# A chunked linear-attention layer with a dense and a routed MLP: the chunk-end decay moves from the states to the keys, a late attention piece moves into the third dense unit, and the routing regions are computed in a column

## The chip, the cores and the metric

One core of one Trainium2 chip runs the whole program. The metric is the device time of one execution in microseconds (us). Differences under about 0.5% (some 4.5 us here) can't be told from no change. The engines are PE (TensorE, the matmuls), ACT (ScalarE), DVE (VectorE), POOL (GpSimd) and SP (which issues DMAs); each works through its own list of instructions in order and waits on semaphores.

## The reference

The input of 4096 tokens of width 256 is layer-normalised. One branch is gated linear attention (4 heads, chunks of 64 tokens, state carried from chunk to chunk within each sequence of 1024 tokens) followed by a dense SiLU MLP. The other branch is a mixture of 8 experts (top 2). Both are added to the input. The core of the attention, cut to what matters:

```python
b = cumsum(g, axis=chunk)                 # g: log decay per token and key column
qe = q * exp(b) * scale
A = tril(qe @ (k * exp(-b)).T)            # within a chunk
o_intra = A @ v
# scan over chunks, state S of 32 x 64 per head
o_inter = qe @ S
kd = k * exp(b_last - b)
S = S * exp(b_last)[:, None] + kd.T @ v
```

## The kernel before

**Attention, 32 tiles.** A tile is 128 tokens, two chunks. The functions named `body(h, q, i)`, one for each engine, are software-pipelined over five tiles: in body i, tile i is loaded and normalised, tile i-1 transposed, tile `a` = i-2 projected to queries, keys, values and gates, tile `b` = i-3 goes through the chunk attention and the state update, tile `c` = i-4 is normalised by head and projected out, and `d` = i-5 gets its second norm. Bodies 0 to 7 are written out, 8 to 31 run in a hardware loop of eight bodies a turn (three turns), 32 to 36 are written out again and are interleaved with the first dense units.

In one body, PE does in this order: the transposition of the keys of tile b (`kt`, L1365), 24 small matmuls for q, k, decay and router of tile a (`qk`, L1342 to L1344), scores (`a`, L1388) and state sums (`m`, L1394) of tile b, the transposition of the normalised input (L1401), the six wide matmuls for values and gates of tile a (`vg`), the transposition of the gated output of tile c (L1415), the output of tile b (`o`, L1424 and L1428), and the output projection of tile c (`wo`).

ACT copies the transposed keys from PSUM (`ken`, L747), then squares x2 of tile d (`sq2`, L750), takes the absolute value of the decay projection (`au`, L757), then exponentials and logarithms, the copy of the values (`v_sb`, L776), the exponentials `eb` and `enb` of the summed decay, and the square of the output (`sq`, L797).

DVE does the rest, among it x2 (L992) and the states. `ke` holds k * exp(-b), so the sums M that PE makes are not yet decayed to the chunk's end; `tst` is the state before its last decay, and the true states are `sts[0] = tst * fac` and `sts[1] = tst * eb[last]` (L1017, L1047), beside two updates of `tst` (L1033, L1055) and `fac` (L1061), the decay at the tile's end or zero at the start of a sequence. POOL does four kinds of elementwise work a body: `rhp`, `og`, `qbd` and others.

**Dense and routed MLP.** `step(h, q, i)` works on units of 256 tokens: PE transposes unit i, runs the up projections of unit i-1 in three groups n = 0, 1, 2 and the down projection of unit i-2. DVE forms `hid` for each group (L1266); group 2 of a unit may start only when `hid` of group 0 has been read out of its banks. Between these, DVE and ACT convert the weights of the experts, and DVE does the routing: `pick`, `places`, `probabilities`, and at the end of step 4 `regions`, which finds for each of 71 tiles of sorted tokens its expert (`etab`). All 128 partitions compute the same 71 x 8 comparisons.

The first part of body 35 (sums of squares, `rh`, `x2`, `og1`, `s2e` on DVE; `sq2` and `n_sb` on ACT) stands between steps 1 and 2 on DVE and ACT, while PE has its part of it inside step 2, ahead of the down projection.

Of the kernel before, what the change touches and what calls it, by code (L numbers as in the profile page):

```python
# [13 lines left out]
P = 128  # L14
U = 4
# [44 lines left out]
def program(nc, x, wqk, wvg, wgk1t, wgk2, bgk2, gnw, anw, mnw, fnw, wr, wo, wup, wdn, out):  # L60
# [35 lines left out]
    with ExitStack() as ctx:  # L96
# [24 lines left out]
        cmp = sb("cmp", [P, MT, E])  # L121
# [105 lines left out]
        tst = over("tst", [P, dv])  # L227
        fac = over("fac", [P, 1])
        sts = over("sts", [P, 2, dv])
# [52 lines left out]
        iota_j = over("iota_j", [P, MT])  # L282
        rj = over("rj", [P, MT])
        sj = over("sj", [P, MT])
        bj = over("bj", [P, MT])
# [203 lines left out]
        def _(pool):  # L489
# [6 lines left out]
            g.memset(tst[:], 0.0).then_inc(sem("cst"), 1)  # L496
# [35 lines left out]
            g.iota(iota_j[:], pattern=[[P, MT]], base=0, channel_multiplier=0, allow_small_or_imprecise_dtypes=True).then_inc(sem("cst"), 1)  # L532
# [180 lines left out]
        def _(act):  # L713
# [23 lines left out]
            def body(h, q, i, part=None):  # L737
# [13 lines left out]
                if A:  # L751
# [5 lines left out]
                    s.activation(au[:], bank[1][:, 0:P], ACT.Abs, bias=bgk[:], scale=ew3[:, 0:1]).then_inc(sem("au_ready"), 1)  # L757
                    act.wait_ge(sem("au_ready"), a.i + 1)
# [29 lines left out]
                if A:  # L788
                    act.wait_ge(sem("bs_ready"), a.i + 1)
                    wait(act, sem("st_steps"), 5 * (a.i - 1))  # L790
# [33 lines left out]
            def step(h, q, i):  # L824
# [34 lines left out]
                if 0 <= i - 1 < NU:  # L859
# [6 lines left out]
                    for n in range(3):  # L866
# [36 lines left out]
            body((NT + 3) // U, 3, NT + 3, 0)  # L903
# [10 lines left out]
        def _(dve):  # L914
# [52 lines left out]
            def body(h, q, i, part=None):  # L967
# [44 lines left out]
                if B:  # L1012

                    n = sem("st_steps")
                    wait(dve, sem("o_done"), b.i)
                    wait(dve, n, 5 * b.i)
                    v.tensor_scalar(sts[:, 0, :], tst[:], fac[:], None, ALU.mult).then_inc(n, 1)  # L1017
# [13 lines left out]
                if B:  # L1031
                    dve.wait_ge(n, 5 * b.i + 1)
                    v.scalar_tensor_tensor(tst[:], tst[:], fac[:], bank[4][:, 0:dv], ALU.mult, ALU.add).then_inc(n, 1)  # L1033
# [11 lines left out]
                if B:  # L1045
                    dve.wait_ge(n, 5 * b.i + 2)
                    v.tensor_scalar(sts[:, 1, :], tst[:], eb[:, bp, CH - 1:CH], None, ALU.mult).then_inc(n, 1)  # L1047
# [4 lines left out]
                if B:  # L1052

                    dve.wait_ge(n, 5 * b.i + 3)
                    v.scalar_tensor_tensor(tst[:], tst[:], eb[:, bp, CH - 1:CH], bank[3][:, NH * CH:NH * CH + dv], ALU.mult, ALU.add).then_inc(n, 1)  # L1055
# [4 lines left out]
                if B:  # L1060
                    v.tensor_tensor(fac[:], eb[:, bp, P - 1:P], keep[:, bass.ds(b.i + 1, 1)], ALU.mult).then_inc(n, 1)  # L1061
# [20 lines left out]
                if A:  # L1082

                    dve.wait_ge(sem("eb_ready"), a.i + 1)
                    wait(dve, sem("qbd_ready"), a.i - 1)
                    v.scalar_tensor_tensor(qe[:, ap, :], bank[1][:, P:2 * P], qsc[:], eb[:, ap, :], ALU.mult, ALU.mult).then_inc(sem("qe_ready"), 1)
# [119 lines left out]
            def regions():  # L1206

                link(v.tensor_tensor(cmp[:], rep(iota_j[:], 2, E), rep(qend[:], 1, MT), ALU.is_ge))
                link(v.tensor_reduce(rj[:], cmp[:], AX, ALU.add))
                link(v.tensor_tensor(cmp[:], rep(iota_j[:], 2, E), rep(rend[:], 1, MT), ALU.is_ge))  # L1210
# [4 lines left out]
                link(v.tensor_scalar(rj[:], rj[:], float(E - 1), 1.0, ALU.min, ALU.add))  # L1215
                v.tensor_copy(etab[:], rj[:]).then_inc(sem("etab_ready"), 1)
# [16 lines left out]
            def step(h, q, i):  # L1233
# [23 lines left out]
                if 0 <= i - 1 < NU:  # L1257
                    w = P * tiles(i - 1)
                    for n in range(3):
# [31 lines left out]
                        if i == 2 and n == 0:  # L1291
                            pick(sc2, m2, oh2)
# [31 lines left out]
            body((NT + 3) // U, 3, NT + 3, 0)  # L1324
            dve.wait_ge(sem("ex_ready"), 1)
            link(v.scalar_tensor_tensor(sc2[:], oh1[:], -3.0e38, scores[:], ALU.mult, ALU.add))
            link(v.tensor_reduce(m2[:], sc2[:], AX, ALU.max))
# [9 lines left out]
        def _(pe):  # L1337
# [17 lines left out]
            def body(h, q, i, part=None):  # L1355
# [5 lines left out]
                if B:  # L1361
# [18 lines left out]
                if B:  # L1380

                    pe.wait_ge(sem("qbd_ready"), b.i + 1)
# [34 lines left out]
                if B:  # L1417
                    pe.wait_ge(sem("st_steps"), 5 * b.i + 3)
                    pe.wait_ge(sem("at_ready"), b.i + 1)
                    wait(pe, sem("og1_ready"), b.i)  # L1420
                    for c_ in range(2):
                        t_ = slice(c_ * CH, (c_ + 1) * CH)
                        for n in range(NH):
                            m.matmul(bank[5][t_, n * dv:(n + 1) * dv], qbd[:, bp, n, t_], sts[:, c_, :], start=n == 0, stop=False, skip_group_check=True)  # L1424
# [189 lines left out]
```

## Time and profile before

| | |
|---|---|
| median of 3 runs | 911.25 us (908.29 to 913.69) |
| the profiled execution's own time | 908.54 us |
| its span (first to last instruction) | 906.8 us |
| mean granted clock of PE | 0.976 of full speed |
| busy: PE / DVE / ACT / POOL | 92% / 69% / 59% / 57% |

The busy shares are means over stages with different limits. The attention fills about the first 270 us; the dense and routed units the rest.

### The profile page before, as it was taken

Reading aid. Unit: us, or ns where it says so; the run is one execution under the profiler, and the core shown is the slowest. Engines: PE = TensorE matmul, PEld = TensorE weight load, DVE = VectorE, ACT = ScalarE, POOL = GpSimd, SP = SyncE. Lnnn points to the kernel's source line nnn. Section 1 sums busy time; section 2 is a strip of 40 time slices with the busy share of each in tenths; the row PEclk is TensorE's granted clock in tenths of the full one; section 3 lists DMA queues with packets and bytes.
Section 4 is the critical chain, followed back from the end, with each engine's and each line's share of the span. In section 5 each row is a group of like instructions: output and inputs, shape, how many; then the busy total and the mean of one; then the engine's idle time right before and its main releaser. Section 6 shows DMA issues by size and latency. Waiting matters only on the chain.

```text
span 906.8 us, 27156 instructions
## 1 busy us (share of the span) xinstructions
PE 831.4 (92%) x8679; PEld 701.2 (77%) x8680; DVE 627.8 (69%) x1577; ACT 536.6 (59%) x1190; POOL 517.4 (57%) x660
## 2 busy tenths in 40 slices
PE   2788999989978698999998999999999999999995
PEld 1456766767647586999997888888888888888995
DVE  4899989989886799999996444444444444445783
ACT  2567878878755464666666555455555555555663
POOL 3356767867641148787716355555555555554663
PEclk9899999999997899999999999999999999999998
DMA  6042222224310416555432222222222222222310
GB/s 190 30 134 73 83 79 76 70 70 131 118 42 25 146 25 159 146 146 135 132 54 59 44 48 45 46 44 43 45 46 46 46 46 46 46 46 37 49 33 4
DMA packets 55040, 65.38 MB, mean 72 GB/s; under 512 B 9632, under 2 KB 50112, under 8 KB 54960
## 3 DMA queue, kind: packets, MB, share of 16 engines
q0 software_dynamic: 20064, 22.05, 15.2%
q1 hardware_dynamic: 34192, 41.54, 14.3%
q8 instruction: 42, 0.69, 0.3%
q10 hardware_dynamic: 704, 0.79, 0.3%
q14 instruction: 38, 0.31, 0.1%
HBM read 38.91 MB, written 26.35 MB: 72 GB/s over the span
## 4 chain that ended last, share of the span: by engine, by line
PE 60%; issue 15%; POOL 12%; DVE 8%; ACT 2%; DMA 1%; POOLq 0%; SPq 0%; DVEq 0%; ACTq 0%
PE bank L1342 18%; PE bank L1343 18%; PE bank L1344 18%; POOL rhp L544 3%; PE bank L1500 3%; POOL qbd L576 2%; POOL og L554 2%; POOL xs L571 2%; DVE hid L1266 1%; PE bank L1557 1%; PE bank L1556 1%; POOL b_sb L560 1%; DVE pm L919 1%; DVE hT_l L1244 1%; DMA fnw_sb<-in_fnw 1%
## 5 line engine op out<-in xcount | busy, mean ns | idle before, releaser
L1342 PE MATMUL bank<-xT_h,wall 128*128 128x256 f16 x1034 | 283.5, 274 | 10.2 <-DVE hid L1266 10.2
L1344 PE MATMUL bank<-xT_h,wall 128*128 128x256 f16 x1034 | 283.6, 274 | 0.0
L1343 PE MATMUL bank<-xT_l,wall 128*128 128x256 f16 x1034 | 283.5, 274 | 0.0
L1266 DVE SCALAR_TENSOR_TENSOR hid<-bank,usc,sg 128x512 f32<-128x512 f32 (+1 forms) x120 | 82.9, 691 | 131.4 <-PE bank L1344 93.2
L1342 PE MATMUL bank<-wall,hT_h 128*128 (+1 forms) x515 | 141.0, 274 | 0.5 <-DVE hT_h L1248 0.5
L1343 PE MATMUL bank<-wall,hT_h 128*128 (+1 forms) x515 | 140.9, 274 | 0.0
L1344 PE MATMUL bank<-wall,hT_l 128*128 (+1 forms) x515 | 140.8, 273 | 0.0
L681 POOL DMA_INDIRECT out_x<-yo,ids x71 | 113.4, 1597 | 32.6 <-issue 30.9
L1342 PEld LDWEIGHTS bank<-xT_h,wall 128*128 (+1 forms) x1034 | 101.8, 98 | 22.6 <-DVE hid L1266 11.1
L835 ACT ACTIVATE hT_h<-hid 128x512 f16<-128x512 f32 (+1 forms) x168 | 99.4, 592 | 28.0 <-DVE hid L1266 26.7
L1343 PEld LDWEIGHTS bank<-xT_l,wall 128*128 (+1 forms) x1034 | 101.8, 98 | 12.3
L1344 PEld LDWEIGHTS bank<-xT_h,wall 128*128 (+1 forms) x1034 | 101.7, 98 | 12.3
L872 ACT ACTIVATE sg<-bank,usc 128x512 f32<-128x512 f32 (+1 forms) x80 | 51.2, 640 | 79.5 <-PE bank L1344 76.0
L1255 DVE SCALAR_TENSOR_TENSOR xT_l<-bank,xT_h 128x512 f16<-128x512 f32 (+1 forms) x56 | 36.3, 649 | 80.1 <-ACT xT_h L858 79.5
L649 POOL DMA_INDIRECT xg<-rows,idg x71 | 78.0, 1098 | 23.5 <-issue 22.6
L692 POOL DMA_INDIRECT meta<-pairs,slot_i x64 | 72.3, 1129 | 19.5 <-issue 19.5
L646 POOL COPY usc<-ext 128x2 f32 x40 | 16.7, 419 | 114.2 <-DVE hid L1266 113.5
L1244 DVE TENSOR_TENSOR hT_l<-hid,hT_h 128x512 f16<-128x512 f32 (+1 forms) x112 | 71.5, 638 | 0.0
L852 ACT ACTIVATE yo<-bank,ysc 128x256 f32<-128x256 f32 x71 | 30.3, 471 | 64.0 <-PE bank L1557 64.0
L544 POOL TENSOR_TENSOR rhp<-rh,half 128x4 f32<-128x4 f32 x32 | 32.5, 1016 | 48.5 <-DVE rh L986 48.4
L1342 PEld LDWEIGHTS bank<-wall,hT_h 128*128 128x128 f16 x515 | 50.7, 98 | 6.8 <-issue 0.7
L1344 PEld LDWEIGHTS bank<-wall,hT_l 128*128 128x128 f16 x515 | 50.6, 98 | 6.0
(267 smaller groups left out, 2149.2 us busy)
## 6 DMA issues: line engine op xcount, KB each, us to landing
stage_u<-in_wup SPq DMA_DIRECT2D x9, 1408.0 KB, 6.5
stage_d<-in_wdn SPq DMA_DIRECT2D x9, 512.0 KB
xin<-in_x SPq DMA_DIRECT2D x32, 128.0 KB, 2.1
rows<-xr SPq DMA_DIRECT2D x32, 128.0 KB, 1.9
rows<-n_sb SPq DMA_DIRECT2D x32, 128.0 KB, 1.7
out_x<-b_sb SPq DMA_DIRECT2D x32, 128.0 KB, 1.8
xg<-rows SPq DMA_DIRECT2D x16, 256.0 KB
out_x<-yo POOLq DMA_DIRECT2D x16, 256.0 KB, 4.5
```

Source lines behind the costliest of these rows:

```text
L544: g.tensor_tensor(rhp[:], rh[:], half[:], ALU.pow).then_inc(sem("rhp_ready"), 1)
L649: g.indirect_dma_start(out=xg[:, x_.q, a, :], out_offset=None, in_=rows, in_offset=bass.IndirectOffsetOnAxis(ap=idg[:, x_.q, a:a + 1], axi ...
L681: g.indirect_dma_start(out=out, out_offset=bass.IndirectOffsetOnAxis(ap=ids[:, w.q, a:a + 1], axis=0), in_=yo[:, w.q, a, :], in_offset=Non ...
L692: g.indirect_dma_start(out=meta, out_offset=bass.IndirectOffsetOnAxis(ap=slot_i[:, m_, k:k + 1], axis=0), in_=pairs[:, m_, k, :], in_offse ...
L835: s.activation(hT_h[:, m_.q, 2 * n:2 * n + 2, 0:w], hid[:, g_, 0:2 * w].rearrange("p (c n) -> p c n", c=2), ACT.Copy).then_inc(sem("hth_re ...
L872: s.activation(sg[:, g_, 0:2 * w], gb[:, 0:2 * w], ACT.Silu, scale=gs_).then_inc(sem("sg_ready"), 1)
L1244: v.tensor_tensor(hT_l[:, m_.q, 2 * n:2 * n + 2, 0:w], hid[:, g_, 0:2 * w].rearrange("p (c n) -> p c n", c=2), hT_h[:, m_.q, 2 * n:2 * n + ...
L1255: v.scalar_tensor_tensor(xT_l[:, q, :, 0:w], bank[0][:, 0:2 * w].rearrange("p (k n) -> p k n", k=KD), XS, xT_h[:, q, :, 0:w], ALU.mult, AL ...
L1266: v.scalar_tensor_tensor(hid[:, g_, 0:2 * w], vb[:, 0:2 * w], vs, sg[:, g_, 0:2 * w], ALU.mult, ALU.mult).then_inc(sem("h_ready"), 1)
L1342: m.matmul(outp, hi, whi, start=first, stop=False, skip_group_check=True)
L1343: m.matmul(outp, hi, wlo, start=False, stop=False, skip_group_check=True)
L1344: return m.matmul(outp, lo, whi, start=False, stop=last, skip_group_check=True)
```

## The change

1. **Decay on the keys.** ACT scales the 64 columns of each chunk of `ke` by the decay at that chunk's end (`eb[last]`, and `fac` for the second chunk) into a new tile `kd`; PE transposes `kd` in place of `ke`. The state sums then come out decayed, and DVE needs two instructions for the states (`s1` and the next `s0`) in place of four. `fac` is computed a body earlier, ahead of `qe`. The scores still use `ke`.
2. **Order in the body.** The transposition follows the 24 small matmuls on PE, and the copy `ken` follows `au` on ACT.
3. **The first part of body 35** on DVE and ACT, with the routing's second maximum, now stands inside step 2, after group 0.
4. **Regions in a column.** Each partition computes one of the 71 region numbers with eight columns; a matmul against the identity spreads the column over all partitions into PSUM, and DVE copies it into `etab`. The column work stands at group 0 of step 4, the matmul after group 1, the copy after group 2.

```diff
@@ ACT, body
                 if B:
-                    act.wait_ge(sem("kt_done"), b.i + 1)
-                    wait(act, sem("m_done"), b.i - 1)
-                    s.activation(ken[:, bp, :], bank[4][:, P:2 * P], ACT.Copy).then_inc(sem("ken_ready"), 1)
+                    act.wait_ge(sem("ke_ready"), b.i + 1)
+                    act.wait_ge(sem("fac_ready"), b.i + 1)
+                    wait(act, sem("kt_done"), b.i)
+                    s.activation(kd[:, 0:CH], ke[:, bp, 0:CH], ACT.Copy, scale=eb[:, bp, CH - 1:CH]).then_inc(sem("kd_ready"), 1)
+                    s.activation(kd[:, CH:P], ke[:, bp, CH:P], ACT.Copy, scale=fac[:, bp:bp + 1]).then_inc(sem("kd_ready"), 1)
...
                     s.activation(au[:], bank[1][:, 0:P], ACT.Abs, bias=bgk[:], scale=ew3[:, 0:1]).then_inc(sem("au_ready"), 1)
+                if B:
+                    act.wait_ge(sem("kt_done"), b.i + 1)
+                    wait(act, sem("m_done"), b.i - 1)
+                    s.activation(ken[:, bp, :], bank[4][:, P:2 * P], ACT.Copy).then_inc(sem("ken_ready"), 1)
@@ ACT, step, group n
+                        if i == 2 and n == 0:
+                            body((NT + 3) // U, 3, NT + 3, 0)
@@ DVE, body
-                    v.tensor_scalar(sts[:, 0, :], tst[:], fac[:], None, ALU.mult).then_inc(n, 1)
...
-                    v.scalar_tensor_tensor(tst[:], tst[:], fac[:], bank[4][:, 0:dv], ALU.mult, ALU.add).then_inc(n, 1)
+                    v.scalar_tensor_tensor(s1[:], s0[:, bp, :], eb[:, bp, CH - 1:CH], bank[4][:, 0:dv], ALU.mult, ALU.add).then_inc(n, 1)
...
-                    v.tensor_scalar(sts[:, 1, :], tst[:], eb[:, bp, CH - 1:CH], None, ALU.mult).then_inc(n, 1)
...
-                    v.scalar_tensor_tensor(tst[:], tst[:], eb[:, bp, CH - 1:CH], bank[3][:, NH * CH:NH * CH + dv], ALU.mult, ALU.add).then_inc(n, 1)
+                    v.scalar_tensor_tensor(s0[:, 1 - bp, :], s1[:], fac[:, bp:bp + 1], bank[3][:, NH * CH:NH * CH + dv], ALU.mult, ALU.add).then_inc(n, 1)
...
-                    v.tensor_tensor(fac[:], eb[:, bp, P - 1:P], keep[:, bass.ds(b.i + 1, 1)], ALU.mult).then_inc(n, 1)
...
+                    v.tensor_tensor(fac[:, ap:ap + 1], eb[:, ap, P - 1:P], keep[:, bass.ds(a.i + 1, 1)], ALU.mult).then_inc(sem("fac_ready"), 1)
                     v.scalar_tensor_tensor(qe[:, ap, :], bank[1][:, P:2 * P], qsc[:], eb[:, ap, :], ALU.mult, ALU.mult).then_inc(sem("qe_ready"), 1)
@@ DVE, regions and step
-                link(v.tensor_tensor(cmp[:], rep(iota_j[:], 2, E), rep(qend[:], 1, MT), ALU.is_ge))
+                link(v.tensor_tensor(cmp[:], iota_j[:].to_broadcast([P, E]), qend[:], ALU.is_ge))
...
+            def region_row():
+                dve.wait_ge(sem("region_spread"), 1)
+                v.tensor_copy(etab[:], bank[7][:, 2 * P:2 * P + MT]).then_inc(sem("etab_ready"), 1)
...
                         if i == 2 and n == 0:
+                            body((NT + 3) // U, 3, NT + 3, 0)
...
+                        if i == 4 and n == 0:
+                            regions()
                         if i == 4 and n == 2:
-                            regions()
+                            region_row()
@@ PE, body and step
                 if B:
-                    pe.wait_ge(sem("ke_ready"), b.i + 1)
-                    wait(pe, sem("st_steps"), 5 * b.i)
-                    m.transpose(bank[4][:, P:2 * P], ke[:, bp, :], ident[:]).then_inc(sem("kt_done"), 1)
...
+                    pe.wait_ge(sem("kd_ready"), 2 * b.i + 2)
+                    wait(pe, sem("st_steps"), 2 * b.i)
+                    m.transpose(bank[4][:, P:2 * P], kd[:], ident[:]).then_inc(sem("kt_done"), 1)
+                    pe.wait_ge(sem("ke_ready"), b.i + 1)
                     pe.wait_ge(sem("qbd_ready"), b.i + 1)
                     wait(pe, sem("at_ready"), b.i)
                     pe.wait_ge(sem("ken_ready"), b.i + 1)
...
+                        if i == 4 and n == 1:
+                            pe.wait_ge(sem("am_dn"), 3)
+                            pe.wait_ge(sem("region_col"), 1)
+                            m.matmul(bank[7][:, 2 * P:3 * P], rj[:].to_broadcast([P, P]), ident[:], start=True, stop=True).then_inc(sem("region_spread"), 1)
```

Three places show how the instructions now stand. The first is ACT in one attention body, from the square of the output to the logarithm, before:

```order
L797 ACTIVATE sq<-bank 128x256 [waits ss_ready,o_done]
L802 ACTIVATE n_sb<-x_122,r_125 128x256 [waits r2_ready]
L806 ACTIVATE sig<-gs_105 128x256 [waits gs_ready,lg_ready]
L747 ACTIVATE ken<-bank 128x128 [waits m_done,kt_done]
L750 ACTIVATE sq_123,s_124<-x_122 128x256 [waits x2_ready]
L757 ACTIVATE au<-bank,bgk,ew_66 128x128 [waits qk_done]
L759 ACTIVATE e_94<-au 128x128 [waits au_ready]
```

and now, where `sq_124` is the same square of x2:

```order
L806 ACTIVATE sq<-bank 128x256 [waits ss_ready,o_done]
L811 ACTIVATE n_sb<-x_123,r_126 128x256 [waits r2_ready]
L815 ACTIVATE sig<-gs_105 128x256 [waits gs_ready,lg_ready]
L749 ACTIVATE kd<-ke,eb 128x64 [waits kt_done,fac_ready,ke_ready]
L750 ACTIVATE kd<-ke,fac 128x64
L753 ACTIVATE sq_124,s_125<-x_123 128x256 [waits x2_ready]
L760 ACTIVATE au<-bank,bgk,ew_66 128x128 [waits qk_done]
L765 ACTIVATE ken<-bank 128x128 [waits m_done,kt_done]
L768 ACTIVATE e_94<-au 128x128 [waits au_ready]
```

The copy `ken` has moved from ahead of the square of x2 to behind `au`, and two scalings stand in its old place.

The second is PE in one attention body, from the last of the 24 small matmuls to the transposition of the input; before, the transposition L1365 stood ahead of all 24:

```order
L1342 MATMUL bank<-w1h,xh 128x8
L1343 MATMUL bank<-w1l,xh 128x8
L1344 MATMUL bank<-w1h,xl 128x8
L1388 MATMUL bank<-qbd,ke 64x256 [waits ken_ready,v_ready,at_ready,qbd_ready]
L1394 MATMUL bank<-v_sb,ken 32x64 x8
L1401 MATMUL bank<-ident,xr 128x128 [waits xl_ready,xr_ready]
```

and now:

```order
L1351 MATMUL bank<-w1h,xh 128x8
L1352 MATMUL bank<-w1l,xh 128x8
L1353 MATMUL bank<-w1h,xl 128x8
L1388 MATMUL bank<-ident,kd 128x128 [waits st_steps,kd_ready]
L1396 MATMUL bank<-qbd,ke 64x256 [waits ken_ready,at_ready,v_ready,qbd_ready,ke_ready]
L1402 MATMUL bank<-v_sb,ken 32x64 x8
L1409 MATMUL bank<-ident,xr 128x128 [waits xl_ready,xr_ready]
```

Now the transposition (L1388) stands directly ahead of the score matmul, which waits for `ken`, the copy of that transposition's result.

The third is PE in step 4, between the second and the third group of up projections; what is there now:

```order
L1351 MATMUL bank<-xT_h,wall 128x256
L1352 MATMUL bank<-xT_l,wall 128x256
L1353 MATMUL bank<-xT_h,wall 128x256
L1552 MATMUL bank<-ident,rj 128x128 [waits region_col,am_dn]
L1351 MATMUL bank<-xT_h,wall 128x256 [waits h_ready]
```

The spreading matmul L1552 and its wait for the column of regions are new; before, the third group followed the second directly.

## Rows read from the trace of the kernel before

**Rows 1.** Stretches: us, busy of PE, PEld, DVE, ACT, POOL (instructions), granted clock, DMA share, GB/s.

```profile
130.00:200.00 70.00, 64.17 (x893) 46.44 (x888) 63.01 (x244) 53.30 (x161) 50.99 (x67) 1.00 0.22 69
```

**Rows 2.** Waits from 70 to 230 us: us in total, times, longest.

```profile
ACT sq L750 <- DVE x L992: 23.6, 23, 3.4
```

**Rows 3.** Timeline of one attention body: start, us, engine, line, what [idle before <- releaser].

```profile
140.73 0.36 ACT L797 ACTIVATE sq<-bank 128x256 f32<-128x256 f32 x1
141.40 0.33 PE L1365 MATMUL bank<-ident,ke 128*128 128x128 f32 x1
141.50 0.77 DVE L982 TENSOR_SCALAR xr<-xin,mv,sd 128x256 f32<-128x256 f32 x1
141.76 0.28 ACT L747 ACTIVATE ken<-bank 128x128 f32<-128x128 f32 x1
142.26 0.41 DVE L992 TENSOR_TENSOR x<-bank,xn 128x256 f32<-128x256 f32 x1
142.71 0.42 ACT L750 ACTIVATE sq<-x 128x256 f32<-128x256 f32 x1 [0.67 <-DVE x L992]
142.79 0.65 PE L1388 MATMUL bank<-qbd,ke 128*64 128x256 f32 x4
143.13 0.44 ACT L757 ACTIVATE au<-bank,bgk,ew 128x128 f32<-128x128 f32 x1
143.82 0.25 DVE L1017 TENSOR_SCALAR sts<-tst,fac 128x64 f32<-128x64 f32 x1
144.95 0.55 DVE L1047 TENSOR_SCALAR sts<-tst,eb 128x64 f32<-128x64 f32 x1
145.00 0.38 PE L1344 MATMUL bank<-w1h,xl 128*128 128x512 f16 x1
145.42 0.48 ACT L776 ACTIVATE v_sb<-bank,ew 128x256 f32<-128x256 f32 x1 [0.32 <-PE bank L1344]
145.50 0.20 PEld L1415 LDWEIGHTS bank<-ident,og 128*128 128x128 f32 x2 [0.61 <-POOL og L554]
146.20 0.15 DVE L1061 TENSOR_TENSOR fac<-eb,keep 128x1 f32<-128x1 f32 x1
147.57 0.36 ACT L797 ACTIVATE sq<-bank 128x256 f32<-128x256 f32 x1
```

**Rows 4.** Timeline of an early body in which PE waited for the copy.

```profile
50.91 0.26 ACT L747 ACTIVATE ken<-bank 128x128 f32<-128x128 f32 x1
51.40 0.23 PEld L1388 LDWEIGHTS bank<-qbd,ke 128*64 128x64 f32 x4 [0.56 <-issue]
```

**Rows 5.** Stretches of 2 us around waits of PE; columns as in rows 1.

```profile
36.00:38.00 2.00, 0.48 (x4) 0.48 (x4) 1.91 (x5) 0.56 (x2) 0.20 (x1) 1.00 0.21 66
40.00:42.00 2.00, 1.55 (x20) 1.46 (x17) 1.64 (x8) 2.00 (x4) 1.02 (x1) 0.50 0.19 65
...
70.00:72.00 2.00, 0.79 (x4) 0.42 (x5) 1.99 (x8) 0.89 (x4) 1.01 (x1) 1.00 0.20 68
```

**Rows 6.** Timelines of PE and DVE in dense steps 2 to 5.

```profile
297.69 0.49 DVE L1247 TENSOR_TENSOR hT_l<-hid,hT_h 128x256 f16<-128x256 f32 x1 [1.12 <-ACT hT_h L835]
300.07 0.40 PE L1342 MATMUL bank<-xT_h,wall 128*128 128x256 f16 x1 [5.25 <-DVE hid L1266]
310.63 0.39 PE L1342 MATMUL bank<-woh,ogT_h 128*128 128x256 f32 x1 [1.60 <-DVE ogT_l L1068]
318.63 0.17 DVE L1179 CAST rem<-pad 128x8 int32<-128x8 f32 x1
330.81 0.28 PE L1342 MATMUL bank<-xT_h,wall 128*128 128x256 f16 x1 [0.86 <-DVE hid L1266]
333.12 0.74 DVE L1266 SCALAR_TENSOR_TENSOR hid<-bank,ext,sg 128x512 f32<-128x512 f32 x1
339.30 1.27 DVE L1208 TENSOR_TENSOR cmp<-iota_j,qend 128x568 f32<-128x568 f32 x1
346.46 0.28 PE L1342 MATMUL bank<-xT_h,wall 128*128 128x256 f16 x1 [4.12 <-DVE hid L1266]
```

More of the change, by code:

```diff
@@ L120, in program @@
         slot_i = sb("slot_i", [P, NT, TOPK], I32)
-        cmp = sb("cmp", [P, MT, E])
+        cmp = sb("cmp", [P, E])
         meta_sb = sb("meta_sb", [P, MT, 2], I32)
@@ L226, in program @@
         ken = over("ken", [P, 2, P])
-        tst = over("tst", [P, dv])
-        fac = over("fac", [P, 1])
-        sts = over("sts", [P, 2, dv])
+        fac = over("fac", [P, 2])
+        s0 = over("s0", [P, 2, dv])
+        s1 = over("s1", [P, dv])
+        kd = over("kd", [P, P])
         sq = over("sq", [P, DV])
@@ L281, in program @@
         iota_e8 = over("iota_e8", [P, E])
[L282 to L285, printed above, removed]
+        iota_j = over("iota_j", [P, 1])
+        rj = over("rj", [P, 1])
+        sj = over("sj", [P, 1])
+        bj = over("bj", [P, 1])
         place[0] = limit
@@ L789, in body @@
                     act.wait_ge(sem("bs_ready"), a.i + 1)
-                    wait(act, sem("st_steps"), 5 * (a.i - 1))
+                    wait(act, sem("st_steps"), 2 * (a.i - 1))
                     s.activation(eb[:, ap, :], bs[:], ACT.Exp, scale=GSCALE).then_inc(sem("eb_ready"), 1)
@@ L902, in _ @@
             early(step, 1)
-            body((NT + 3) // U, 3, NT + 3, 0)
             early(step, 2)
@@ L1031, in body @@
                 if B:
-                    dve.wait_ge(n, 5 * b.i + 1)
-                    v.scalar_tensor_tensor(tst[:], tst[:], fac[:], bank[4][:, 0:dv], ALU.mult, ALU.add).then_inc(n, 1)
+                    n = sem("st_steps")
+                    wait(dve, n, 2 * b.i)
+                    v.scalar_tensor_tensor(s1[:], s0[:, bp, :], eb[:, bp, CH - 1:CH], bank[4][:, 0:dv], ALU.mult, ALU.add).then_inc(n, 1)
                 if A:
@@ L1085, in body @@
                     wait(dve, sem("qbd_ready"), a.i - 1)
+                    wait(dve, sem("kd_ready"), 2 * (a.i - 1))
+                    v.tensor_tensor(fac[:, ap:ap + 1], eb[:, ap, P - 1:P], keep[:, bass.ds(a.i + 1, 1)], ALU.mult).then_inc(sem("fac_ready"), 1)
                     v.scalar_tensor_tensor(qe[:, ap, :], bank[1][:, P:2 * P], qsc[:], eb[:, ap, :], ALU.mult, ALU.mult).then_inc(sem("qe_ready"), 1)
@@ L1291, in step @@
                         if i == 2 and n == 0:
+                            body((NT + 3) // U, 3, NT + 3, 0)
+                            dve.wait_ge(sem("ex_ready"), 1)
+                            link(v.scalar_tensor_tensor(sc2[:], oh1[:], -3.0e38, scores[:], ALU.mult, ALU.add))
+                            link(v.tensor_reduce(m2[:], sc2[:], AX, ALU.max))
                             pick(sc2, m2, oh2)
@@ L1323, in _ @@
             early(step, 1)
[L1324 to L1327, printed above, removed]
             early(step, 2)
@@ L1417, in body @@
                 if B:
-                    pe.wait_ge(sem("st_steps"), 5 * b.i + 3)
+                    pe.wait_ge(sem("st_steps"), 2 * b.i + 1)
                     pe.wait_ge(sem("at_ready"), b.i + 1)
@@ L1423, in body @@
                         for n in range(NH):
-                            m.matmul(bank[5][t_, n * dv:(n + 1) * dv], qbd[:, bp, n, t_], sts[:, c_, :], start=n == 0, stop=False, skip_group_check=True)
+                            m.matmul(bank[5][t_, n * dv:(n + 1) * dv], qbd[:, bp, n, t_], (s0[:, bp, :], s1[:])[c_], start=n == 0, stop=False, skip_group_check=True)
                     for n in range(NH):
```

23 lines of the change are left out of this document (8 added, 15 removed).

## Prediction

> **What bounds the kernel now.** I read the stretches first, then the waits, then the timeline of one body. In the looped attention DVE is busy 63.0 of 70 us and PE 64.2, at full granted clock [rows 1]: two engines near their limit. The longest wait there is ACT's for x2, 23 times, about 1 us each [rows 2]. The timeline of one body shows the period: from one square of the output to the next is 147.57 - 140.73 = 6.84 us [rows 3]. Within it the reader is to see three things. ACT reaches the square of x2 early and idles 0.67 us, until DVE has made x2. PE goes from its small matmuls to the scores at 142.79 with no wait, since the keys were transposed at 141.40 and copied at 141.76, while PE was busy with other work. And PE has next to no slack later: its last wide matmul, 0.38 long, starts at 145.00, and the transposition of the gated output follows at 145.50, released by POOL. Matmuls overlap, so PE could have gone on somewhere between 145.0 and 145.4: it can be late by 0.1 to 0.5 us, I take 0.3, before that delays anything.
>
> In the dense steps that follow, PE waits four times, 5.25, 1.60, 0.86 and 4.12 us, always for DVE [rows 6].
>
> **Part 1 and 2, the attention body: what is saved.** On DVE the two state scalings go, at most 0.25 + 0.55 us a tile by their durations [rows 3]; `fac` is moved, not removed (0.15). At best DVE's own work is 0.65 us a tile shorter. The second scaling took 0.55 where the first, of the same shape, took 0.25. The Trainium skill's page "SBUF — State Buffer" (section "Who interferes with whom") says that DVE's two-port operations and GpSimd hold a shared pair of ports exclusively and block each other, while ACT waits for nobody; the two durations agree with that. By that rule 0.30 of the second is POOL's blocking, which would meet another DVE operation instead, and the saving would be 0.35 a tile in place of 0.65.
>
> **What is added.** On ACT two scalings of 128 x 64, no more than `ken`'s 0.28 each. They stand ahead of the square of x2, where ACT idles 0.67 us, so they cost nothing; without that cover they would cost up to 0.56.
>
> **What is moved, and this decides.** PE now transposes after its small matmuls and at once waits for the copy. On ACT that copy is behind the square of x2 and `au`. So the scores wait for: x2 (made at 142.26 to 142.67), its square (142.71), `au` (143.13), the copy, and the way back to PE.
> - `au` to copy: at least 0.28 (the copy's own length, as issue spacing), at most `au`'s 0.44 [rows 3]. I take 0.30, since the copy doesn't need `au`'s result.
> - the copy: 0.28 [rows 3].
> - copy to PE: in the early body PE did wait for this copy; it ended at 51.17, and PE's weight load began at 51.40 [rows 4], 0.23.
>
> So the scores start at 143.13 + 0.30 + 0.28 + 0.23 = 143.94, 1.15 us later than 142.79. Queued behind them on PE are the state sums, the transposed input and the wide matmuls, so `v_sb` on ACT, 2.63 us behind the scores, is late by the same. From `v_sb` to the next square of the output ACT goes through its list with hardly a gap, 147.57 - 145.42 = 2.15; some 0.1 of it goes, since the transposition that its second copy waits for no longer waits for POOL. The square then gates DVE's head sums, x2 and so the next copy: a closed loop. Around it: square of output to `au` 143.13 - 140.73 = 2.40; `au` to scores 0.81; scores to `v_sb` 2.63; `v_sb` to square 2.05; and some 0.05 for `fac`, which now stands ahead of `qe` and `ke` at the end of DVE's list, just before the head sums (0.15 long, half of it in the time in which DVE waits for the square). Sum 7.94 against 6.84: **1.1 us a tile slower**. DVE's saved 0.65 us doesn't lie on this loop: none of what goes stands between the head sums and x2.
>
> The bounds of it: had x2 come in time, PE's own round trip would stay: transposition 0.33, hand-over to ACT 0.03 (141.73 to 141.76), copy 0.28, back 0.23, less about 0.1 of PE time for the transposition's old place and the 0.3 of slack: 0.45 a tile. On the other side, with 0.44 between `au` and the copy and no 0.1 regained, 1.35. DVE's `xr` before x2 took 0.77 [rows 3] while POOL made `qbd`; that overlap stays, because both follow the same exponential.
>
> How many tiles: the 24 of the loop, and of the bodies written out some five at full price (4 to 7, 32, 33 have both tiles; in the earliest PE also waits for other things). 29 x 1.1 = **32 us**; by the bounds 13 to 39.
>
> **Part 3, the piece inside step 2.** Before, DVE did that piece, then idled 1.12 for ACT [rows 6], then made the xT and `hid` that PE waited 5.25 us for. Now `hid` comes first, so PE resumes some 4 us earlier. But DVE has the same list of work up to the residual `ogT_l` that PE waits for at 310.63, and it idles nowhere else for long: only the 1.12 goes. PE's wait moves from 300 to just ahead of 310.63 and becomes longer than 1.60. Gain 1.1; against it, the lower clock that the longer wait may bring then falls on step 3, where DVE waits for PE. I take a gain of 1, between -1 and +2.
>
> **Part 4, regions.** DVE's work from 339.30 to the next copies at 344.2, 4.9 us, ends the 4.12 us wait at 346.46. Now eight small operations of some 0.2 (row 318.63: 0.17 plus the hand-over) take 1.6 and a last copy 0.24, so 3 us of DVE go. But PE's spreading matmul stands ahead of the third group of step 4 and waits for the column. Before, PE began that group at 330.81; DVE finished what stands ahead of the column at 333.12 [rows 6], so the column is there at 333.1 + 1.6 = 334.7: PE waits 3.9 us more there. It gets back the 4.12 later, as it then comes to step 5 that much later and DVE earlier. Net gain 0, between -2 (a longer spell at the lower clock) and +1.
>
> The initial constants are of other sizes (POOL, under 0.1 us each, during the first loads): nothing.
>
> **Sum.** 908.5 (the profiled execution; span 906.8 and 1.7 around it) + 32 - 1 - 0 = 939.5. The median of the runs shown is 2.7 above the profiled one, so 942; I say **941 us**, 3% slower.
>
> **Rivals.**
> - *DVE was the bound, and its saving counts (faster).* If the scores could start by 143.1 (within PE's 0.3 of slack) the loop above would not close, and 0.65 x 29 = 19 us would go: about 891. For it: DVE's 63 of 70 us. Against it: the copy would then have to begin at 143.1 - 0.23 - 0.28 = 142.6, and the transposition that feeds it comes after the last small matmul, where PE was at 142.79 less 0.1 for the old place. Chance 0.07.
> - *The two cancel, or PE's late scores eat only what DVE frees.* Within 0.5%: 0.04.
> - *Only PE's round trip costs*, because x2 and `au` are earlier than I think: 0.45 x 29 = 13, less 1: 923. Against it: ACT already idles for x2 now [rows 2]. 0.12.
> - *PE's clock falls in the loop.* Each tile now has a wait of some 1.3 us on PE. After 36 to 40 us, where PE was busy 0.48 of 2 us, its clock was at 0.50, the lower of its levels (1.2 GHz); around 70 us, with a wait of 1.2 us, it stayed at 1.00 [rows 5]. At the lower level the 2.63 us from scores to `v_sb` at most double; if it fell in a third of the tiles, 10 x 2.6 = 26 more: 967. The page "TensorE: Matmul & The Clock Gate" of the Trainium skill (part 1) has the clock go down after idleness and return with sustained work; by that rule too the price would come with every long wait. 0.08.
> - *The forecast*, 0.9 to 1.35 a tile: 931 to 949. 0.69.
>
> **How the numbers follow.** The likeliest case gives 941, its own range 931 to 949. Slower takes the last three: 0.89. Faster 0.07, same 0.04 (0.5% is about what a measurement of this kernel can tell from no change). For eight in ten the range takes in the round-trip case and reaches part of the way to the clock case: 922 to 957.
>
> **What would show it.** Right: the looped bodies take about 7.9 us in place of 6.84; PE waits for the copy `ken` about 1.2 us ahead of each score matmul; ACT still idles before the square of x2; DVE idles where it did not, before the mask of the scores; POOL's copy of the gates no longer holds PE. In the dense steps PE's waits of 5.25 and 4.12 us are gone, a wait of some 4 to 6 us ahead of the output projection of step 2 and one of some 4 us ahead of the spreading matmul stand in their place. Wrong: a loop period at or below 6.84, or DVE still busy throughout, would mean that the copy comes in time, and the forecast fails by its sign. A granted clock below 1 in the loop would mean that the price is higher than my sum.

## The result: 4.9% slower, and the profile after

| | before | after |
|---|---|---|
| median | 910.88 us (4 runs, 908.29 to 913.69) | 953.95 us (4 runs, 952.66 to 954.63) |
| ratio | | 1.049, 95% interval 1.046 to 1.053 |
| the profiled execution | 908.54 us, span 906.8, clock 0.976 | 954.63 us, span 952.9, clock 0.962 |

The kernel before was run again beside each later group of experiments; its medians were 907.85 us (the first four kernels below), 909.03 (the next four) and 909.44 (the last four), and each ratio below is to the one of its group.

The attention loop went from two nearly full engines to none. The first view is the same stretch of after as in [rows 1] (us, busy of PE, PEld, DVE, ACT, POOL, granted clock, DMA share, GB/s):

```profile
130.00:200.00 70.00, 56.67 (x769) 40.50 (x768) 50.42 (x199) 48.52 (x154) 45.23 (x59) 0.98 0.19 63
```

Both stretches hold one turn of the loop. DVE is busy 12.6 us less of 63, PE 7.5 less of 64, but most of that only says that fewer bodies fit into 70 us. Over eight bodies with one turn, from a square of the output to the eighth after it, the work itself hardly changed, in before and in after:

```profile
140.73:198.07 57.34, 54.06 (x745) 38.78 (x745) 53.48 (x209) 45.30 (x138) 43.20 (x56) 1.00 0.23 74
```

```profile
162.29:230.43 68.14, 55.04 (x747) 39.60 (x745) 49.37 (x192) 47.77 (x154) 43.72 (x56) 0.97 0.19 62
```

DVE does 4.1 us less in eight bodies, 0.51 a body; PE does no less than before. The waits of after from 90 to 250 us (us in total, times, longest) name what ends the idle time; of these, the waits of before had only the last [rows 2]:

```profile
PE bank L1396 <- ACT ken L765: 26.8, 19, 3.5
...
DVE at L1032 <- issue: 22.0, 19, 1.6
...
ACT sq L753 <- DVE x L1002: 16.6, 19, 3.0
```

PE now waits for the copy `ken` ahead of each score matmul, and DVE, whose next work is the mask of those scores, waits with it. The timeline of one body, to be laid beside [rows 3]:

```profile
162.29 0.36 ACT L806 ACTIVATE sq<-bank 128x256 f32<-128x256 f32 x1
162.32 0.16 DVE L1088 TENSOR_TENSOR fac<-eb,keep 128x1 f32<-128x1 f32 x1 [0.45 <-ACT eb L800]
...
163.24 0.77 DVE L992 TENSOR_SCALAR xr<-xin,mv,sd 128x256 f32<-128x256 f32 x1
163.26 0.34 ACT L749 ACTIVATE kd<-ke,eb 128x64 f32<-128x64 f32 x1
163.50 0.34 ACT L750 ACTIVATE kd<-ke,fac 128x64 f32<-128x64 f32 x1
164.00 0.41 DVE L1002 TENSOR_TENSOR x<-bank,xn 128x256 f32<-128x256 f32 x1
164.26 0.31 PE L1388 MATMUL bank<-ident,kd 128*128 128x128 f32 x1
164.45 0.42 ACT L753 ACTIVATE sq<-x 128x256 f32<-128x256 f32 x1 [0.61 <-DVE x L1002]
164.86 0.44 ACT L760 ACTIVATE au<-bank,bgk,ew 128x128 f32<-128x128 f32 x1
165.21 0.26 ACT L765 ACTIVATE ken<-bank 128x128 f32<-128x128 f32 x1
165.72 0.65 PE L1396 MATMUL bank<-qbd,ke 128*64 128x256 f32 x4 [1.16 <-ACT ken L765]
...
168.15 0.38 PE L1423 MATMUL bank<-ident,og 128*128 128x128 f32 x2
168.35 0.47 ACT L785 ACTIVATE v_sb<-bank,ew 128x256 f32<-128x256 f32 x1 [0.83 <-PE bank L1353]
...
170.31 0.36 ACT L806 ACTIVATE sq<-bank 128x256 f32<-128x256 f32 x1
```

From square to square it is now 8.02 us. The transposition of the keys is done at 164.57, yet its copy starts at 165.21: ACT must first wait for x2, square it and take `au`. The copy ends at 165.47, and PE's scores start 0.25 later.

**Where the 46.1 us of span went**, read from the starts of the square of the output in the two timelines:

| stretch | before | after | difference |
|---|---|---|---|
| to the first square, and from it to the second | 48.88 | 49.93 | +1.0 |
| three periods, behind bodies 4, 5 and 6 | 27.06 | 36.18 | +9.1 |
| 20 ordinary periods of the loop (mean 6.87, then 8.03) | 137.38 | 160.66 | +23.3 |
| two turns of the loop | 18.98 | 23.80 | +4.8 |
| the loop's exit | 9.74 | 8.11 | -1.6 |
| last four periods | 37.20 | 42.06 | +4.9 |
| from the last square to the end (dense and routed units) | 627.56 | 632.16 | +4.6 |

The three early periods lost 3.0 us each, where those of the loop lost 1.2. This is the timeline of after in the second of them, around the scores:

```profile
62.52 2.43 DVE L968 SCALAR_TENSOR_TENSOR wall<-stage_u,fu,wall 128x1408 f16<-128x1408 f32 x1
64.86 0.41 DVE L986 TENSOR_REDUCE ss<-sq 128x4 f32<-128x256 f32 x1
65.19 0.40 DVE L992 TENSOR_SCALAR xr<-xin,mv,sd 128x256 f32<-128x256 f32 x1
...
65.58 0.41 DVE L1002 TENSOR_TENSOR x<-bank,xn 128x256 f32<-128x256 f32 x1
66.03 0.42 ACT L753 ACTIVATE sq<-x 128x256 f32<-128x256 f32 x1 [2.35 <-DVE x L1002]
...
66.79 0.27 ACT L765 ACTIVATE ken<-bank 128x128 f32<-128x128 f32 x1
67.31 0.85 PE L1396 MATMUL bank<-qbd,ke 128*64 128x256 f32 x4 [3.02 <-ACT ken L765]
```

A weight conversion of 2.43 us stands on DVE ahead of the head sums and x2. Since the copy now follows x2, PE waits 3.02 us in place of the 1.16 of an ordinary body, and its granted clock falls. Before, with the same conversion in the same place, the clock stood at 1.00 in every stretch of 2 us from 50 to 80 us. The stretches of after (columns as in [rows 1]) show the low clock there, behind a turn of the loop and, last, in the dense steps, but not in an ordinary body (the third line):

```profile
68.00:70.00 2.00, 2.00 (x23) 1.10 (x22) 1.28 (x8) 0.56 (x2) 1.44 (x3) 0.50 1.00 370
...
156.00:158.00 2.00, 1.85 (x23) 0.97 (x24) 0.39 (x3) 0.99 (x3) 1.80 (x3) 0.59 0.00 0
...
166.00:168.00 2.00, 2.00 (x28) 1.01 (x25) 1.19 (x8) 0.98 (x3) 1.75 (x4) 1.00 0.24 81
...
352.00:354.00 2.00, 2.00 (x8) 1.91 (x9) 0.46 (x2) 0.00 (x0) 0.00 (x0) 0.50 0.64 209
```

In the dense steps PE's four waits of [rows 6], 11.83 us in all, became these four, 15.33 us. The second of them, ahead of the transposition of `og`, is new; the spreading matmul is the last:

```profile
337.36 0.28 PE L1351 MATMUL bank<-xT_h,wall 128*128 128x256 f16 x1 [1.04 <-DVE hid L1273]
...
340.98 0.41 PE L1423 MATMUL bank<-ident,og 128*128 128x128 f32 x2 [1.48 <-issue]
...
351.85 0.58 PE L1351 MATMUL bank<-woh,ogT_h 128*128 128x256 f32 x1 [6.75 <-DVE ogT_l L1069]
...
380.05 0.77 PE L1552 MATMUL bank<-ident,rj 128*128 128x128 f32 x2 [6.06 <-DVE rj L1218]
```

### The profile page after: what moved, and what is told of

It is laid out like the page before. It is cut to its first block, busy times and chain, and to the rows that moved or that the text cites. A ratio compares the mean times of both kernels' runs of the same rounds, so it can differ in the third digit from the quotient of the medians.

```text
span 952.9 us, 27170 instructions
## 1 busy us (share of the span) xinstructions
PE 840.1 (88%) x8681; PEld 706.2 (74%) x8682; DVE 607.7 (64%) x1513; ACT 547.4 (57%) x1254; POOL 518.2 (54%) x660
## 3 DMA queue, kind: packets, MB, share of 16 engines
q1 hardware_dynamic: 34192, 41.54, 13.5%
## 4 chain that ended last, share of the span: by engine, by line
PE 66%; issue 14%; DVE 9%; ACT 6%; POOL 3%; DMA 1%; DVEq 1%; SPq 0%; POOLq 0%; ACTq 0%
PE bank L1351 19%; PE bank L1352 19%; PE bank L1353 19%; PE bank L1508 2%; PE bank L1396 2%; PE bank L1409 1%; PE bank L1569 1%; PE bank L1568 1%; ACT eg L793 1%; ACT au L760 1%; DVE hid L1273 1%; DVE x L1002 1%; ACT ogT_h L789 1%; PE bank L1402 1%; ACT eb L800 1%
## 5 line engine op out<-in xcount | busy, mean ns | idle before, releaser
L693 POOL DMA_INDIRECT meta<-pairs,slot_i x64 | 74.4, 1163 | 19.5 <-issue 19.5
L1396 PE MATMUL bank<-qbd,ke 128*64 128x256 f32 x128 | 24.4, 455 | 49.6 <-ACT ken L765 49.6
L577 POOL TENSOR_TENSOR qbd<-qe,hmask 128x512 f32<-128x512 f32 x32 | 33.3, 1041 | 57.7 <-DVE qe L1089 57.7
```

The source lines that it names most:

```text
L693: g.indirect_dma_start(out=meta, out_offset=bass.IndirectOffsetOnAxis(ap=slot_i[:, m_, k:k + 1], axis=0), in_=pairs[:, m_, k, :], in_offse ...
L1396: ins = m.matmul(bank[3][t_, 0:NH * CH], ke[:, bp, t_], qbd[:, bp, :, t_], start=True, stop=True)
```

## The experiments

The theory: the **order** (transposition behind the small matmuls, copy behind x2's square and `au`) closes a loop from the square of the output over x2, the copy and the scores to the next square, and the arithmetic is nearly free. The rivals: the arithmetic or the dense parts cost; DVE's saved work counts; PE's round trip to ACT and back costs alone.

**Halves of the change.** The first kernel keeps the dense parts of before and takes only the attention part of the change; the second does the reverse. The first against the changed kernel (the regions go back likewise):

```diff
-                        if i == 2 and n == 0:
-                            body((NT + 3) // U, 3, NT + 3, 0)
...
             early(step, 1)
+            body((NT + 3) // U, 3, NT + 3, 0)
```

> The kernel before with the attention body of the change (decay on the keys, transposition behind the small matmuls, copy behind the absolute value), the late piece and the regions as before. Theory: the copy behind x2 makes the loss in the attention, where the changed kernel was 41.5 us late at the end of its last attention body; so 41 to 43 us over before, loop period 8.0 us. Rival, the dense parts carry a good part of the 43: then 10 us less.

> The kernel before with the late piece inside step 2 and the regions in a column, the attention body as before. Theory: the waits of PE move, they don't go; 3 to 6 us over before, with PE's waits of some 6 us ahead of the output projection and of some 4 to 6 us ahead of the spreading matmul. Rival: they only looked bad because the attention ran late before them; alone they give 1 to 5 us back.

Attention alone: 952.06 us, ratio 1.047 (1.042 to 1.051), loop period 8.01. Dense alone: 911.37, ratio 1.003 (1.001 to 1.005), loop period 6.84, and in PE's timeline the same two long waits:

```profile
309.40 0.58 PE L1349 MATMUL bank<-woh,ogT_h 128*128 128x256 f32 x1 [6.75 <-DVE ogT_l L1069]
...
336.84 0.77 PE L1551 MATMUL bank<-ident,rj 128*128 128x128 f32 x2 [5.75 <-DVE rj L1216]
```

The loss is in the attention; the dense parts lose some 3 us rather than gain.

**Order alone.** The kernel before, with `ke` still transposed and the states as they were; only the two places change (the same lines go from their old places):

```diff
@@ ACT: behind au
+                if B:
+                    act.wait_ge(sem("kt_done"), b.i + 1)
+                    wait(act, sem("m_done"), b.i - 1)
+                    s.activation(ken[:, bp, :], bank[4][:, P:2 * P], ACT.Copy).then_inc(sem("ken_ready"), 1)
@@ PE: behind the small matmuls
+                    pe.wait_ge(sem("ke_ready"), b.i + 1)
+                    wait(pe, sem("st_steps"), 5 * b.i)
+                    m.transpose(bank[4][:, P:2 * P], ke[:, bp, :], ident[:]).then_inc(sem("kt_done"), 1)
```

> The kernel before, its decay arithmetic untouched; only the transposition of the keys moved behind the 24 small matmuls on PE and its copy behind the absolute value on ACT. Theory (the order alone closes the loop): period 7.9 us in place of 6.85, 35 to 42 us over before. Rival (the two scalings on ACT and the earlier fac make it): period below 7.2, less than 10 us over before.

949.57 us, ratio 1.045 (1.040 to 1.050); its waits from 110 to 230 us:

```profile
PE bank L1387 <- ACT ken L757: 21.3, 14, 3.7
```

So two moved instructions make 41.7 us over the kernel before, where the whole attention part made 44.2. The ordinary period is 7.84; the 0.17 up to 8.01 comes with the arithmetic, and lies between the square of the output and x2: x2 starts 1.54 behind the square here, as before, and 1.71 behind it in the change, where `fac` stands in between. The three early periods are 12.31, 11.34 and 12.64, as in the changed kernel.

**The change with the scores freed from the copy.** On ACT `ken` stands right behind x2's square; on PE the scores and the first transposition of `xr` no longer wait for it, and the state sums follow the second:

```diff
@@ PE
-                    pe.wait_ge(sem("ken_ready"), b.i + 1)
-                    pe.wait_ge(sem("v_ready"), b.i + 1)
...
                     for k in range(KD):
+                        if k == 1 and B:
+                            pe.wait_ge(sem("ken_ready"), b.i + 1)
+                            pe.wait_ge(sem("v_ready"), b.i + 1)
```

> The changed kernel, but the copy stands right behind the square of x2, ahead of the absolute value, and on PE only the state sums wait for it: the scores and the first transposition of the input go ahead of them. The arithmetic is that of the change. Theory: nothing but 0.1 to 0.3 us of the wait stays, period 6.8 to 7.2 us, 915 to 925 us in all. Rival (the arithmetic makes the loss): period stays near 8, 945 or more.

916.12 us, ratio 1.008 (1.006 to 1.010); ordinary period 6.89 to 6.98. With every operation of the change in place the loop is back within 0.1 us of 6.85: in this order the arithmetic costs next to nothing, and saves nothing. (No run has the arithmetic in the order of before.) Of the 8.3 us that are left over before, the dense parts take about 2.8 by the kernel above. In the profiled execution the two turns are 2.2 longer than before, the early periods 1.7, the 20 ordinary ones together 0.8, and the exit is 1.7 shorter.

**x2 out of the loop.** The change, with `au` and `ken` ahead of x2's square on ACT:

```diff
-                if 0 <= i - 5 < NT and part in (None, 0):
-                    act.wait_ge(sem("x2_ready"), d.i + 1)
-                    s.activation(sq2[:], x2[:, dp, :], ACT.Square, ...
...
                     s.activation(ken[:, bp, :], bank[4][:, P:2 * P], ACT.Copy).then_inc(sem("ken_ready"), 1)
+                if 0 <= i - 5 < NT and part in (None, 0):
+                    act.wait_ge(sem("x2_ready"), d.i + 1)
+                    s.activation(sq2[:], x2[:, dp, :], ACT.Square, ...
```

> The changed kernel, but on ACT the absolute value and the copy stand ahead of the square of x2, so that the copy no longer waits for x2; PE as in the change. Theory: x2 and its square leave the loop, PE's own round trip to ACT and back stays, and the square comes later; period 7.3 to 7.7 us, 925 to 940 us in all. Rival (x2 is not on the loop, the round trip alone makes the 1.17): period stays at 8.0, 950 or more.

928.36 us, ratio 1.021 (1.017 to 1.025); period 7.60. The timeline of ACT in it:

```profile
157.78 0.46 ACT L757 ACTIVATE au<-bank,bgk,ew 128x128 f32<-128x128 f32 x1 [0.59 <-PE bank L1353]
158.14 0.27 ACT L762 ACTIVATE ken<-bank 128x128 f32<-128x128 f32 x1
158.30 0.42 ACT L765 ACTIVATE sq<-x 128x256 f32<-128x256 f32 x1
```

`au` now waits for PE's small matmuls, not for x2. PE still waits 0.75 us for the copy in this body, and the period is 0.75 above before: that is PE's own round trip, with `au` in it. x2 made the other 0.4. The three early periods are 8.74, 8.84 and 9.34, what they were before (8.83, 8.90, 9.33), and the two turns 9.22 and 9.28 (before 9.57, 9.41): both excesses of the change hang on x2.

**Conversions in the middle.** The change, with the three conversions behind bodies 4 to 6 moved ahead of the mask on DVE, where it waits for PE's scores:

```diff
+                if middle:
+                    middle()
...
+            middles = {4: lambda: lo_up(0, 0), 5: lambda: lo_up(0, 1), 6: lambda: lo_dn(0)}
-                if i == 4:
-                    lo_up(0, 0)
```

> The changed kernel, with the three conversions of the first expert's weights on DVE moved from the end of bodies 4, 5 and 6 to the place ahead of the mask of the scores, where DVE waits. Theory: at the end of the body they delay x2 and so the copy, PE's wait grows to 3 us and its granted clock falls to 0.5 for some 6 us; moved, bodies 4 to 6 take 8.5 to 10 us in place of 11.3 to 12.7, 5 to 9 us less in all. Rival (these bodies are slow for ACT's conversions or the loads): no change.

942.28 us, 11.7 less than the change by the medians (1.2% by the ratios), ratio 1.037 (1.033 to 1.041). The three periods are 8.37, 7.99 and 7.97, together 11.9 less than in the change, and in the stretches around them the clock stays at full speed, as in this one:

```profile
68.00:70.00 2.00, 1.64 (x27) 1.30 (x25) 2.00 (x8) 1.44 (x7) 1.69 (x2) 1.00 1.04 366
```

**The dense parts one by one**, each put into the kernel before:

```diff
@@ piece
                         if i == 2 and n == 0:
+                            body((NT + 3) // U, 3, NT + 3, 0)
@@ regions
-                        if i == 4 and n == 2:
+                        if i == 4 and n == 0:
                             regions()
+                        if i == 4 and n == 2:
+                            region_row()
```

> The kernel before with the late piece inside step 2 alone. Theory: PE's wait of 5.25 us moves ahead of the output projection and becomes 6 to 7, and the lower clock after it falls on step 3: 0 to 3 us over before. Rival: the 4 us that the first wait loses come out as time, 2 to 4 us under before.

> The kernel before with the regions in a column alone. Theory: the wait of 4.12 us ahead of step 5's third group goes, one of 4 to 6 us ahead of the spreading matmul comes: 0 to 3 us over before. Rival: the 3 us of work that DVE no longer does come out as time, 2 to 4 us under before.

The piece: 911.91, ratio 1.002 (1.000 to 1.005), a difference within what can't be told from no change. The regions: 910.55, ratio 1.001 (0.999 to 1.003), not told from nothing. PE's waits between 281 and 360 us, first with the piece:

```profile
PE bank L1343 <- DVE ogT_l L1069: 6.7, 1, 6.7
PE bank L1343 <- DVE hid L1267: 6.0, 3, 4.1
```

and with the regions:

```profile
PE bank L1550 <- DVE rj L1215: 5.8, 1, 5.8
PE bank L1348 <- DVE hid L1270: 5.2, 1, 5.2
PE bank L1348 <- DVE ogT_l L1068: 3.2, 1, 3.2
```

With the piece the first wait went from 5.25 to about 1 and the second from 1.60 to 6.7; with the regions 0.86 and 4.12 became one of 5.8. Waits moved, and their sum grew, from 11.83 to 14.2 with the piece, counting the 1.5 ahead of the transposition of `og`, and with the regions too. But of the latter growth 1.6 is the wait of 3.2 us ahead of `ogT_l`, before 1.60, which lies ahead of the edit in the program. It goes with PE's clock: in this execution it was 0.87 in 302 to 304 and 1.00 in 304 to 306, before 0.50 in both; PE was done earlier, and waited for DVE until 310.40, before until 310.63.

**Is the arithmetic worth anything?** Two kernels. One has the change's attention with the scores freed from the copy and the conversions in the middle, dense parts as before. The other is the kernel before with the two state scalings cut from 64 columns to 1; the other columns stay zero, so it leaves out most of the states' part of the output:

```diff
-                    v.tensor_scalar(sts[:, 0, :], tst[:], fac[:], None, ALU.mult).then_inc(n, 1)
+                    v.tensor_scalar(sts[:, 0, 0:1], tst[:, 0:1], fac[:], None, ALU.mult).then_inc(n, 1)
```

> The decay on the keys with the scores free of the copy (as in the run with free scores), the three conversions in the middle of bodies 4 to 6, and late piece and regions as before. Theory: all that the change lost is regained, and its saved DVE work finds PE as the next limit (6.9 us a body with free scores against 6.85 before): within 0.5% of before, 907 to 914. Rival (the saved DVE work counts once the copy is out of the way): 895 or less.

> The kernel before with its two state scalings on DVE cut from 64 columns to one (the other columns of the states stay zero, so this part of the output is left out): most of the work that the change saves on DVE, without its order. Theory: DVE's work was not what set the period alone, the chain over POOL and ACT is nearly as long: period 6.7 to 6.85, 0 to 5 us under before. Rival (DVE was the bound): 0.4 to 0.5 us a tile, period below 6.5, 12 us or more under before.

909.05 us, ratio 1.001 (0.998 to 1.003), ordinary period mostly 6.89; and 907.82, ratio 0.999 (0.997 to 1.002), period 6.80. The two light scalings, from DVE's timeline:

```profile
153.74 0.20 DVE L1017 TENSOR_SCALAR sts<-tst,fac 128x1 f32<-128x1 f32 x1
...
154.83 0.20 DVE L1047 TENSOR_SCALAR sts<-tst,eb 128x1 f32<-128x1 f32 x1
```

They take 0.40 in place of the 0.80 of [rows 3], and the period gains 0.05. So DVE's state work does not set the time.

**A chain over POOL in the kernel before.** In [rows 3] PE's transposition of the gated output waits 0.61 for POOL, and POOL had waited for `s2e`, a small DVE operation that stood behind a wide one. POOL's timeline in the same body:

```profile
144.20 0.55 POOL L549 TENSOR_TENSOR r<-s2e,half 128x1 f32<-128x1 f32 x1 [0.76 <-DVE s2e L1021]
...
144.72 0.73 POOL L554 TENSOR_TENSOR og<-og,gs 128x256 f32<-128x256 f32 x1
```

Two kernels move `s2e` ahead of that wide operation (`og1`), and the logarithm of the gates behind the square of the output on ACT: the first in the kernel before, the second in the first kernel of the pair above.

```diff
@@ DVE
+                    v.tensor_scalar(s2e[:, dp:dp + 1], s2[:, dp:dp + 1], 1.0 / D, 1e-6, ALU.mult, ALU.add).then_inc(sem("s2e_ready"), 1)
                 if C and part in (None, 0):
...
@@ ACT
                     s.activation(sq[:], bank[5][:, 0:DV], ACT.Square).then_inc(sem("sq_ready"), 1)
+                    s.activation(gs1[:], eg[:], ACT.Ln, bias=ones[:, 0:1]).then_inc(sem("lg_ready"), 1)
```

> The kernel before, its arithmetic untouched, with s2e on DVE ahead of og1, so that POOL's r2 comes ahead of the gates' multiplication without a wait, and on ACT the logarithm of the gates behind the square of the output. Theory (the chain over POOL is what sets the period together with DVE): 0.1 to 0.3 us a tile, 3 to 9 us under before. Rival (DVE's list alone sets it): no change.

> The free scores with conversions in the middle, late piece and regions as before, and s2e ahead of og1 and the logarithm behind the square on top. Theory: DVE has room here, so the shorter chain over POOL counts until PE's own list (some 6.6 us) is the limit: 900 to 908. Rival (PE is the limit already): as the run without the two moves.

897.25 us, ratio 0.989 (0.985 to 0.993), mostly 6.57 or 6.58 a period: faster than both kernels. And 903.35, ratio 0.995 (0.993 to 0.997), 6.74 a period. POOL's timeline in the first:

```profile
151.72 0.55 POOL L549 TENSOR_TENSOR r<-s2e,half 128x1 f32<-128x1 f32 x1
152.23 0.73 POOL L554 TENSOR_TENSOR og<-og,gs 128x256 f32<-128x256 f32 x1
```

POOL's `og` starts 3.43 us behind the square at 148.80, where before it was 3.99 (144.72 behind 140.73, after a wait of 0.76 for `s2e`). From 70 to 230 us PE's weight load for the transposition waits for `og` in 4 bodies, 2.1 us in all; before it was 22 bodies and 15.8 us. Which of the two moves does it was not taken apart. Nor is it settled why the second kernel gains less: its ordinary body is 0.17 longer. In its trace DVE waits for PE ahead of the mask in 22 bodies, 13.5 us in all, where the first has one such wait of 0.2; no run tests whether that is the cause.

## Why the prediction was right, and where it was not

The time lies in the range of 922 to 957, and 5 us above the 931 to 949 of the likeliest case. The forecast difference was 32 for the attention and -1 for the dense steps; measured were 41.5 and 4.6 in the profiled executions. So the mechanism and its price for an ordinary tile held, but the sum did not: both of its terms came out too low, and the time is inside the range because the range had been stretched towards the case of the falling clock. (By the working's own sum 0.9 a tile gives 936, not the 931 that it names as the lower end.)

**The loop: right by mechanism and size.** Its four terms, in the body shown, came out as 2.57 from square to `au` (forecast 2.40, and 0.05 for `fac`), 0.86 to the scores (0.81), 2.63 to `v_sb` (2.63) and 1.96 to the square (2.05): 8.02 against 7.94. `fac`, put at 0.05, is the largest miss here: x2 comes 1.71 behind the square, before 1.53 and in the order-only kernel 1.54, and the 0.17 between the periods of that kernel and the change is of that size. The saved DVE work was put at 0.65 a tile; as `fac` runs before and after, the two scalings alone are 0.80 by [rows 3], and the rival that counts on them would have been 23 us and not 19. Nothing else in the sum hangs on it.

**The cover: right.** The two scalings on ACT took 0.34 each, not 0.28, and ACT still idled 0.61 before x2's square.

**How many tiles at which price: mis-sized.** "29 x 1.1 = 32" put one price on all. The 20 ordinary periods cost 23.3 (1.16 each), but the attention as a whole 41.5. The three early periods cost 9.1 in place of 3.3, the two turns 4.8 in place of some 2. In both places DVE is late at the head sums, behind a conversion or the turn, and the copy inherits that lateness. The early excess over the loop's own 8.03 is 12.1 us, of which moving the conversions gave back 11.9 by the periods. Of it, 6.5 was there before, as excess of the three periods over 6.85; the other 5.6 is what the change adds beside its ordinary price. It lies behind the scores: from the scores to the next square of the output the three bodies take 6.88, 6.14 and 6.83 us where an ordinary one takes 4.59, together 6.1 more, and each begins in stretches at 0.50; with the conversions moved it is 4.58, 4.66 and 4.59, at full clock. The two turns show the same, 6.14 and 6.15 behind the scores, 3.1 more, with the clock at 0.50 to 0.66 in the first 4 us (156 to 160, 224 to 228). So the lower clock is the likely cause of both, though no run held the clock while keeping the wait. The exit, which varied from 8.0 to 10.9 us over the kernels, stays open.

**The piece: mis-sized, and likely by its sign.** Forecast a gain of 1, with a loss of up to 1; measured a loss of 2.2 by the ratio (0.3 to 4.1 by its interval), which lies under the 4.5 that can't be told from no change. The waits went where the prediction put them, but the one ahead of the output projection is 6.75, not 4 to 6. Two assumptions of the term failed. DVE's list got only 0.3 us shorter and not 1.1 (from the conversion ahead to `ogT_l` 17.92 in place of 18.21), because two operations of `pick` slowed down by 0.9 together; the timelines of DVE in after, and in before:

```profile
340.26 0.90 DVE L1171 TENSOR_TENSOR eqm<-sc,m 128x256 f32<-128x256 f32 x1
341.19 0.83 DVE L1172 SCALAR_TENSOR_TENSOR key<-eqm,iota_e 128x256 f32<-128x256 f32 x1
```

```profile
299.93 0.42 DVE L1168 TENSOR_TENSOR eqm<-sc,m 128x256 f32<-128x256 f32 x1
300.38 0.42 DVE L1169 SCALAR_TENSOR_TENSOR key<-eqm,iota_e 128x256 f32<-128x256 f32 x1
```

In after POOL works through the piece beside them (its `og` and `b_sb` run from 340.16 to 341.75); before, POOL had ended at 297.9. The Trainium skill's page "SBUF — State Buffer" (section "Who interferes with whom") says that a DVE instruction with two inputs in SBUF contends with a POOL instruction that reads SBUF; these rows agree. And the lower clock now falls where PE is the later engine: 0.50 at 352 to 354, where DVE is busy 0.46 of 2 us; before, the low stretch was at 300 to 306, with DVE busy throughout and PE waiting for it afterwards.

**The regions: near zero, as forecast**, though the wait is 6.06 where the working gives 0.86 + 3.9 = 4.8. PE reached it 0.9 us ahead of DVE's `hid`, before 0.1, and the column took 2.07, not 1.6: its first comparison alone took 0.58.

**The rivals.** *DVE was the bound*: refuted; half the time of the two scalings away, and no gain, and none with all of the change's arithmetic once the scores are free. *Only PE's round trip*: with x2 out of the way it is 0.75 a tile, not 0.45; `au`, which stays ahead of the copy, is part of the difference. *The clock falls in the loop*: not in ordinary bodies, 1.00 behind a wait of 1.16; it does behind waits of 3 us, and that is where most of the attention's loss beyond the forecast sits. So the granted clock below 1, given as a sign that the price is higher, was one.

## What to carry to other kernels

When an instruction is moved behind others on an in-order engine, add up what its consumers now wait for, all the way round to the same instruction of the next body; an operation saved off that loop is worth nothing, as 0.4 us of DVE work here. Price the moved wait separately wherever the engine ahead of it is late for other reasons (conversions, the turn of a loop), for there it lengthens most. And a wait that moves from one place to another is not free even when its length stays: look at which engine is late behind it.

## What the runs showed of the hardware

- The granted clock stayed at 1.00 with a PE wait of 1.16 us in every body of 8 us, and stood at 0.50 in a stretch behind a wait of 3.02 us, where PE was then busy throughout.
- ACT's scaling of 128 x 64 from SBUF took 0.34 us, longer than its copy of 128 x 128 from PSUM, 0.26.
- DVE's `xr`, 128 x 256, took 0.77 at 163.24 beside POOL's `qbd`, and 0.40 at 65.19, where POOL was idle.
- Cutting DVE's two state scalings from 64 columns to 1 took them from 0.25 and 0.55 to 0.20 each; the 128 x 568 comparison of [rows 6] took 1.27, its 128 x 8 form 0.58.
